# Edge data kept with each message, and round B run over the stored rows in source order

### Which function is being tuned?

```python
def _edge_weights(edge_attr, w1, b1, w2, b2):
    return jax.nn.relu(edge_attr @ w1 + b1) @ w2 + b2     # 48 -> 48 -> 320
...
sh1 = rhat * sqrt(3)                                       # 3 numbers for each edge
w = _edge_weights(edge_attr, fc0...)                       # round A
x = node_attr[dst]                                         # 16 features
msg_s = einsum('ei,eij->ej', x, wa) * inv
msg_v = einsum('ei,eij,ec->ejc', x, wb, sh1) * inv
out = seg_mean(concat([msg_s, msg_v]), src, N)             # 16 + 12 for each node
s0, v0 = batch norm of both parts of out
w = _edge_weights(edge_attr, fc1...)                       # round B
path_a = einsum('ei,eij->ej', s0[dst], wa)
path_b = einsum('eic,ec,eij->ej', v0[dst], sh1, wb) / sqrt(3)
msg = (path_a + path_b) / sqrt(NS + NV)
node1 = seg_mean(msg, src, N)                              # 16 for each node
```

### What was edited?

Round A now stores 86 floats for each edge instead of 32: the node number within the bin, the message (28 floats), the 3 numbers of `sh1`, the `dst` number and the 48 attributes. It loads `dst` and the attributes in a second layout for that, and ScalarE copies four fields into each row. Tiles 0 to 3 of a group go to one table and tiles 4 to 7 to another, each with its own bins; a group of the later stages is 512 rows of each. The sum after round A works on both halves of a group apart (VectorE joins twice as much, GpSimd does the additions to the node sums). Round B no longer runs over the edges in `dst` order: it reads the stored rows, gathers the `dst` rows from the table of the new node values with 8 indirect DMAs of 28 floats on GpSimd, turns the attributes with 8 fp32 matmuls against the identity, computes the messages as before, and sums them at once with one-hot matrices (4 tiles on VectorE, 4 on ScalarE). The messages of round B are not stored, the one-hot pick of rows and the sum stage after round B are gone, and so are the row numbers kept in memory between the rounds.

```diff
...
+VEC_AT, S_AT, SH_AT, DST_AT, ATTR_AT, ROW = 2, 14, 34, 37, 38, 86
+TURN_AT = ROW - 64
+SUM_W = 1 + NV * SH + NS
...
+    rows_d = [dram(f"rows{h}_d", ((GCAP + 1) * HALF, ROW)) for h in range(2)]
+    bin_d = dram("bin_d", (2 * 8 * P,), I32)
...
+                    sp.dma_start(dst_in[:, own, :], dst_cols[:, bass.ds(g * TPG, GPT * TPG)]).then_inc(R.ld_rest[u], 16)
+                    sp.dma_start(attr_in[:, own, :, :], attr_rows[bass.ds(it * 2 + u, 1), :, :].rearrange(
+                        "a p (s t c) -> p (a s) t c", s=GPT, t=TPG)).then_inc(R.ld_rest[u], 16)
...
+            def half_group(g, end):
+                sp.reg_mov(own_half, g)
+                sp.reg_alu(own_half, own_half, end, ALU.min)
+                return sp.snap(own_half, min_val=0, max_val=NG + NB)
+
+            def feed_back():
+                R = RB
+                ends = group_ends()
+                turns = sp.value_load(sum_turns[0:1, 0:1], min_val=TURNS - 2, max_val=STURNS - 2) + 2
 
                 def turn(it, first=False):
                     for s in range(GPT):
                         g = it * GPT + s
                         if not first:
-                            done = (g if n == 0 else turns * GPT + g) - (GPT - 1)
-                            sp.wait_ge(R.hot, done)
-                            sp.wait_ge(R.hot_too, done)
-                            sp.wait_ge(R.parted, done)
-                        sp.dma_start(srow[:, s, :, :], rows_d[bass.ds(g * EPG, EPG), :].rearrange("(p t) c -> p t c", t=TPG)
-                                     ).then_inc(R.ld[s], 16)
-
-                turn(0, n == 0)
+                            sp.wait_ge(R.rows_free, g - (GPT - 1))
+                            sp.wait_ge(R.hot_too, g - (GPT - 1))
+                            sp.wait_ge(R.turned, g - (GPT - 1))
+                        for h in range(2):
+                            at = half_group(g, ends[h])
+                            sp.dma_start(brow[:, s, 4 * h:4 * h + 4, :], rows_d[h][bass.ds(at * HALF, HALF), :].rearrange(
+                                "(p t) c -> p t c", t=4)).then_inc(R.ld[s], 16)
+
+                turn(0, True)
                 with sp.Fori(1, turns) as it:
                     turn(it)
 
-            feed(RA, h_parts, NS)
...
+                pool.wait_ge(R.row_put, g + 1)
                 pool.wait_ge(R.idx_ready, g + 1)
                 pool.sem_inc(paced, 1)
                 for t in range(TPG):
-                    pool.indirect_dma_start(out=rows_d, out_offset=bass.IndirectOffsetOnAxis(ap=ui[:, s, t:t + 1], axis=0),
-                                            in_=M[:, s % GPT, t, 0:ROW], in_offset=None).then_inc(R.scattered[s % GPT], 16)
-
-            def edges(R, tab, width, xcols):
+                    pool.indirect_dma_start(out=rows_d[t // 4], out_offset=bass.IndirectOffsetOnAxis(ap=ui[:, s % GPT, t:t + 1], axis=0),
...
+                def add(g, s, first):
+                    for h in range(2):
+                        at = pool.value_load(bin_sb[0:1, bass.ds(g + h * 8 * P, 1)], min_val=0, max_val=NB - 1)
+                        if h == 0:
+                            pool.wait_ge(R.joined, g + 1)
+                        if h or not first:
+                            pool.wait_ge(R.added, 2 * g + h)
+                        own = node_sum[:, bass.ds(at * (4 * SW), 4 * SW)]
+                        pool.tensor_tensor(own, own, node_new[:, s % 2, h, :], ALU.add).then_inc(R.added, 1)
...
+            def back():
+                R = RB
+                turns = pool.value_load(sum_turns[0:1, 0:1], min_val=TURNS - 2, max_val=STURNS - 2) + 2
+
+                def body(it, first):
+                    for s in range(GPT):
+                        g = it * GPT + s
+                        pool.wait_ge(R.ld[s], 32 * it + 32)
+                        if not first:
+                            pool.wait_ge(R.x_free, g - (GPT - 1))
+                        pool.sem_inc(paced, 1)
+                        for t in range(TPG):
+                            gather(bxg[:, s, t, 0:TAB], s_tab, brow[:, s, t, DST_AT:DST_AT + 1].bitcast(I32), R.gathered[s])
...
+                        for h in range(2):
+                            for m in range(4):
+                                for t in range(4):
+                                    last = pe.matmul(sides[s][:, h, m * 3 * SW:(m + 1) * 3 * SW], node_hot[:, s, 4 * h + t, m * P:(m + 1) * P],
+                                                     row_parts[:, s, 4 * h + t, :, :].rearrange("p q c -> p (q c)"),
+                                                     start=t == 0, stop=t == 3)
...
+                def turn_attr(g, s, it):
+                    pe.wait_ge(R.ld[s], 32 * it + 32)
+                    wait_past(pe, R.ea_copied, g)
+                    for t in range(TPG):
+                        half, k = slice(64 * (t // 4), 64 * (t // 4) + 64), t % 4
+                        last = pe.matmul(banks[1][half, k * P:(k + 1) * P], brow[:, s, t, TURN_AT:ROW], ident_sb[:, :], start=True, stop=True)
+                    last.then_inc(R.turned, 1)
+
+                def hidden(g, s):
+                    pe.wait_ge(R.ea_copied, g + 1)
+                    wait_past(pe, R.relu, g)
+                    pe.matmul(banks[0][:, :], w1_sb[1][:, :], bea[:, s % 2, :], start=True, stop=True).then_inc(R.hid, 1)
+
+                def weights(g, s, k, first=False):
+                    pe.wait_ge(R.relu, g + 1)
+                    if not (first and k < 2):
+                        pe.wait_ge(R.prod, 4 * g + k - 1)
+                    for j in range(2):
+                        half = slice(64 * j, 64 * j + 64)
+                        last = pe.matmul(wide[k % 2][:, j, 0:WN], bhT[half, s % 2, k * P:(k + 1) * P],
+                                         w2_sb[1][half, :], start=True, stop=True)
+                    last.then_inc(R.weights, 1)
+
+                def nodes(g, s, first):
+                    pe.wait_ge(R.hot, g + 1)
+                    pe.wait_ge(R.hot_too, g + 1)
+                    pe.wait_ge(R.parted, g + 1)
+                    if not first:
+                        pe.wait_ge(R.joined, g - 1)
+                    for h in range(2):
+                        for m in range(4):
+                            at = (4 * h + m) * 3 * NS
+                            for t in range(4):
+                                last = pe.matmul(pair[:, s % 2, at:at + 3 * NS], bhot[:, s % 2, 4 * h + t, m * P:(m + 1) * P],
+                                                 bparts[:, s % 2, 4 * h + t, :, :].rearrange("p q c -> p (q c)"), start=t == 0, stop=t == 3)
+                    last.then_inc(R.summed, 1)
+
+                def body(it, first, last):
+                    for s in range(GPT):
+                        g = it * GPT + s
+                        f = first and s == 0
+                        weights(g, s, 0, f)
+                        weights(g, s, 1, f)
+                        if not (last and s == GPT - 1):
+                            hidden(g + 1, (s + 1) % GPT)
+                        if not (last and s + 2 >= GPT):
+                            turn_attr(g + 2, (s + 2) % GPT, it + (s + 2) // GPT)
+                        weights(g, s, 2)
+                        weights(g, s, 3)
+                        if not f:
+                            nodes(g - 1, (s - 1) % GPT, first and s < 3)
...
+                def put_row(g, s, it):
 
                     act.wait_ge(R.ld_rest[s // GPT], R.rest * it + R.rest)
                     wait_past(act, R.scattered[s % GPT], 16 * TPG * (it * 2 + s // GPT))
-                    act.copy(M[:, s % GPT, :, 0], sd[:, s, 32:40]).then_inc(R.id_put, 1)
+                    own = M[:, s % GPT, :, :]
+                    act.activation(own[:, :, 0], sd[:, s, 32:40], ACT.Relu, bias=ones[:, 0:1])
+                    act.copy(own[:, :, SH_AT:SH_AT + SH], sd[:, s, 0:24].rearrange("p (t c) -> p t c", c=SH))
+                    act.copy(own[:, :, DST_AT].bitcast(I32), dst_in[:, s, :])
+                    act.copy(own[:, :, ATTR_AT:ROW], attr_in[:, s, :, :]).then_inc(R.row_put, 1)
...
+                def copy_attr(g, s, first=False):
+                    act.wait_ge(R.turned, g + 1)
+                    if not first:
+                        act.wait_ge(R.hid, g - 1)
+                    act.copy(bea[:, s % 2, :], banks[1][:, :]).then_inc(R.ea_copied, 1)
+
+                def relu(g, s, first=False):
+                    act.wait_ge(R.hid, g + 1)
+                    if not first:
+                        act.wait_ge(R.weights, 4 * g - 4)
+                    act.activation(bhT[:, s % 2, :], banks[0][:, :], ACT.Relu, bias=b1_sb[1][:, :]).then_inc(R.relu, 1)
+
+                def cast0(g, s, first):
+                    act.wait_ge(R.red, 4 * g + 4)
+                    if not first:
+                        act.wait_ge(R.summed, g - 1)
```

(199 more changed lines are left out.)

448 lines of the change are left out of this document (215 added, 233 removed).

### What did one profiled run look like?

The page is one execution under the profiler, slowest core; times in us unless marked ns, Lnnn a source line. Parts: engine busy times, 40 slices in busy tenths (PEclk is TensorE's granted clock), DMA queues, the critical chain, the costliest instruction groups (busy, mean ns, idle before and its releaser), DMA issues.

```text
span 24427.0 us, 490442 instructions
## 1 busy us (share of the span) xinstructions
PE 15670.4 (64%) x142725; PEld 8963.9 (37%) x142725; DVE 19190.6 (79%) x36705; ACT 9462.4 (39%) x21642; POOL 15697.5 (64%) x17811
## 2 busy tenths in 40 slices
PE   5234777777777777766664666666666666655554
PEld 2222333333333333346664222222222222224444
DVE  8116888888888888889999777777777777778888
ACT  1002333333333333379996111111111111129998
POOL 0774777777777777754442777777777777763333
PEclk6556888888888888877776666667666666665555
DMA  4222222222222222211111222222222222211111
GB/s 142 50 50 99 68 68 68 68 70 69 68 68 68 68 68 68 68 45 44 44 44 59 69 69 70 72 69 69 69 69 69 69 69 69 71 56 47 47 47 45
DMA packets 1282956, 1594.90 MB, mean 65 GB/s; under 512 B 617155, under 2 KB 1144643, under 8 KB 1172934
## 3 DMA queue, kind: packets, MB, share of 16 engines
q1 hardware_dynamic: 790964, 1271.19, 15.6%
q0 software_dynamic: 470464, 293.47, 5.3%
q10 hardware_dynamic: 21458, 29.44, 0.3%
HBM read 1267.70 MB, written 325.13 MB: 65 GB/s over the span
## 4 chain that ended last, share of the span: by engine, by line
POOL 29%; DVE 25%; issue 24%; DMA 7%; ACT 7%; PE 4%; DVEq 2%; POOLq 1%; ACTq 1%; SPq 0%
POOL rows_d L674 26%; DVE arena L1453 9%; DMA rows_d<-arena 6%; DVE arena L1531 5%; ACT arena L1136 4%; DVE arena L1441 4%; POOL arena L565 3%; PE wide L892 2%; DVE arena L1539 2%; ACT arena L1127 1%; DVEq L1536 1%; DVE arena L1461 1%; PE bank L872 1%; ACT arena L1131 1%; PE bank L881 1%
## 5 line engine op out<-in xcount | busy, mean ns | idle before, releaser
L674 POOL DMA_INDIRECT rows_d<-arena x13312 | 12768.9, 959 | 4551.3 <-issue 4084.0
L892 PE MATMUL wide<-w,arena 64*128 64x320 f32 x26624 | 6777.5, 601 | 4883.5 <-DVE arena L1441 4467.0
L1441 DVE TENSOR_TENSOR arena<-wide,arena 128x640 f32<-128x640 f32 x6656 | 5320.1, 820 | 610.9 <-PE wide L892 202.2
L1453 DVE TENSOR_REDUCE arena<-arena 128x40 f32<-128x640 f32 (+1 forms) x6656 | 5327.1, 811 | 430.2 <-DMA rows_d<-arena 400.2
L892 PEld LDWEIGHTS wide<-w,arena 64*128 64x128 f32 x26624 | 2640.1, 234 | 7993.0 <-DVE arena L1441 4738.6
L1068 ACT COPY arena<-arena 128x8 f32<-128x8 f32 x1664 | 341.3, 205 | 11338.6 <-DMA rows_d<-arena 11338.6
L1531 DVE TENSOR_SCALAR arena<-ids,arena 128x512 bf16<-128x512 f16 x10608 | 3539.0, 401 | 100.9 <-issue 94.7
L727 POOL TENSOR_TENSOR arena<-arena 128x232 f32<-128x232 f32 (+1 forms) x1768 | 1034.8, 585 | 3182.2 <-ACT arena L1127 3182.1
L872 PE MATMUL bank<-arena,w 128*128 128x512 f32 x3328 | 2809.7, 939 | 0.0
L1136 ACT ACTIVATE arena<-ids,arena 128x512 bf16<-128x512 f16 x3536 | 2352.1, 712 | 0.0
L937 PE MATMUL bank<-arena 128*128 128x87 bf16 (+1 forms) x28288 | 1524.5, 228 | 1216.3 <-DVE arena L1531 597.1
(11 more groups left out here) (184 smaller groups left out, 14258.3 us busy)
## 6 DMA issues: line engine op xcount, KB each, us to landing
arena<-in_attr SPq DMA_DIRECT2D x416, 1024.0 KB
arena<-rel SPq DMA_DIRECT2D x416, 1024.0 KB
arena<-rows_d SPq DMA_DIRECT2D x1768, 128.0 KB, 2.0
rows_d<-arena POOLq DMA_INDIRECT x13312, 2.1
arena<-side SPq DMA_DIRECT2D x416, 80.0 KB
arena<-s_parts SPq DMA_DIRECT2D x832, 21.0 KB
side<-arena SPq DMA_DIRECT2D x16, 1040.0 KB
z_tab<-arena ACTq DMA_DIRECT2D x49, 320.0 KB, 2.1
```

Of the source, the lines that this page charges most:

```text
L674: pool.indirect_dma_start(out=rows_d, out_offset=bass.IndirectOffsetOnAxis(ap=ui[:, s, t:t + 1], axis=0), in_=M[:, s % GPT, t, 0:ROW], in_ ...
L892: last = pe.matmul(wide[k % 2][:, j, 0:WN], hT[half, s % 2, k * P:(k + 1) * P], w2_sb[r][half, :], start=True, stop=True)
L1441: tt(prod[:, k % 2].rearrange("p t (j i) -> p t j i", i=I), wide[k % 2][:, :, 0:WN].rearrange("p t (j i) -> p t j i", i=I), xg[:, s % GPT, ...
L1453: red(M[:, s % GPT, k:TPG:4, out_at:out_at + J], prod[:, k % 2].rearrange("p t (j i) -> p t j i", i=I), AX, ALU.add).then_inc(R.red, 1)
```

### How long did it take before?

| | |
|---|---|
| median of 3 runs | 24478.16 us |
| profiled execution, its own time | 24428.75 us |
| span of its core | 24427.0 us |
| mean granted TensorE clock | 0.709 |
| TensorE matmuls / weight loads | 15670.4 us (64%) / 8963.9 us (37%) |
| VectorE | 19190.6 us (79%) |
| ScalarE | 9462.4 us (39%) |
| GpSimd | 15697.5 us (64%) |
| the chain that ended last | POOL 29%, DVE 25%, issue 24%, DMA 7%, ACT 7%, PE 4% |

### What happened to the run time?

New time over old: 0.9555, so faster.

The changed kernel took 23386.93 us (median of 3 runs, 23350.54 to 23388.92) against 24478.16 us before: ratio 0.9555, 95% interval 0.9532 to 0.9578, faster by 1,091 us. The prediction had said 24,100 us.

What follows compares the result with a forecast made beforehand. GpSimd bounds round B at 10.1 us a group; the merged loop takes 10.2 to 10.3 ms instead of 10.9. Less 0.35 ms in round A's sum, with 0.1 ms each way: net about 0.35 ms faster, 24,100 us, range 23,200 to 25,100.

Steps and rivals of the forecast that it cites:

- 0.6 to 0.7 ms won in round B: Round B and its sum, together 10.9 ms, become one loop of 884 groups taking 10.2 to 10.3 ms.
- 0.1 ms each way: Clearing two tables costs about 0.1 ms; dropping the split and store of parts gives 0.1 ms back.
- GpSimd stays as a floor of 10.1 us: New round B loop: GpSimd still issues 8 indirect DMAs a group, so 10.1 us a group stays, 8.9 ms.
- VectorE needs 11.3 us: New round B loop: VectorE has 10.2 us of work a group and about 1.1 us of waits on its own results.
- The turning of attributes adds 3.4 us of TensorE, and VectorE stalls on it, 11.5 to 11.7 us: New round B: turning, some 3.4 us between second and third weight matmuls, with only two buffers for VectorE; group 11.5 to 11.7 us.
- The sum after round A gets 0.35 ms longer, since the join doubles: Sum after round A: turns from ScalarE-bound to VectorE-bound, about 0.4 us more a group, 0.35 ms.
- Round A kept its time: Round A: stays bound by GpSimd's 8 indirect DMAs, with no longer time expected for wider rows.
- The forecast's strongest way to the slower side: Round B: turning costs 5 us or VectorE and TensorE fail to overlap; groups 12.8 us, kernel near 25,200 us; slower given 0.34.

### Why the gain was about three times the forecast

The kernel became 1,091 us faster where 0.35 to 0.4 ms was forecast (the forecast's own terms, 0.6 to 0.7 ms won in round B, 0.35 ms lost in the sum after round A and 0.1 ms each way, add up to 0.25 to 0.35 ms). The direction and the main mechanism, a sum moved under time that GpSimd needs anyway, were right; two terms of the sum were too dear, and a third came out near for the wrong reasons.

**The main cause.** The sum stage after round B is gone (one-hots from 21859.0 to 24336.4 us, 2.48 ms), and its work costs 0.9 ms inside round B: without the on-the-spot sum the changed kernel's span fell from 23348.8 to 22430.9 us (one execution). It is that cheap because GpSimd's 8 indirect DMAs hold a group at 10.0 us in any case (9.99 us a group with the sum left out), while VectorE, ScalarE and TensorE had time to spare there: ScalarE was busy 848.50 of 7,400 us of round B before, VectorE 5328.00. Round B's period rose only from 10.1 to 11.02 us. With 884 groups instead of 832 the new loop and the end take 9,829 us, where round B, its sum and the end took 11,002 us. The granted TensorE clock rose too (mean 0.709 before, 0.806 after), but TensorE did not set either stage before: in 7,000 us of round B the multiplies waited 40.5 us for its weights, and in the sum ScalarE was busy 2313.83 of 2,400 us.

**"GpSimd stays as a floor of 10.1 us": right.** Gathers took 0.945 us and scatters 0.959 us. It was a floor and not the limit: with 4 of 8 gathers left out the kernel took 23355.07 us, unchanged.

**"VectorE needs 11.3 us": near the measured 11.02 us by luck, wrong in both parts.** The prediction put 10.2 us of work and 1.1 us of waits; the trace has 8.9 us busy and 2.1 us idle, so two errors of about 1 us cancelled. The work was too high because durations of single rows were added up, while consecutive instructions of VectorE overlap in the trace: four one-hots at 0.403 us were taken as 1.6 us, and four took 1.21 us (989.2 us over 817 groups, at a mean duration of 0.364 us). The busy times of all its lines add up to 9.6 us a group, the engine's own to 8.9 us. The idle time was too low because reading a bin number into a register was given no price of its own: 0.85 and 0.64 us stand before the two additions, 1.53 us a group. In the sum stages before, the read stood ahead of the wait for the matmuls, and VectorE sat idle 0.14 us before an addition (121.3 us over 839 in the sum after round A). With both reads moved to before the join the kernel took 22487.31 us, 900 us less, the idle time before the additions fell to 0.29 us a group, and the period fell to GpSimd's 10.05 us. So VectorE's own chain set the period, and at least 0.97 us of the 11.02 us was these reads.

**"The turning of attributes adds 3.4 us of TensorE, and VectorE stalls on it, 11.5 to 11.7 us": the first step that failed.** The turning took 1.70 us a group (1385.7 us over 817 groups), half the estimate, which had gone by the columns and time of the hidden layer at a granted clock of 0.69; the new round B ran at 0.87, where the hidden layer itself took 1.43 us a group; even twice that is 2.9 us, so its time for a column did not carry over to these shorter matmuls. Above all VectorE hardly ever waited for weights (0.5 us in the whole run). With the turning done twice, 2.69 us a group, the kernel took 23361.34 us, unchanged. The 0.2 to 0.4 us that were added to VectorE's 11.3 us for this, and the 0.28 us of the 11.3 us that were not there, are 0.58 us on 884 groups (11.6 us, the middle of the forecast, against 11.02 us): 0.5 ms of missed gain.

**"The sum after round A gets 0.35 ms longer, since the join doubles": the second step that failed.** Its one-hots ran from 10597.2 to 13228.9 us before and from 10716.3 to 13354.4 us after, 2,632 and 2,638 us. The join did grow, from 507 to 870 ns, but the forecast counted the work that VectorE gains and left out what the same change takes from it: the addition of 471 ns goes to GpSimd. Three VectorE lines of the stage before (10700 to 13200 us, 839 groups: one-hots, addition, half of the joins), then two after (10900 to 13200 us, 771 groups: one-hots, half of the joins):

```profile
L1531 DVE TENSOR_SCALAR arena<-ids,arena 128x512 bf16<-128x512 f16 x5034 | 1678.9, 399 | 0.0
...
L1543 DVE TENSOR_TENSOR arena<-arena 128x116 f32 x839 | 395.4, 471 | 121.3
...
L1539 DVE TENSOR_REDUCE arena<-bank 128x116 f32<-128x348 f32 x420 | 213.1, 507 | 0.0
...
```

```profile
L1716 DVE TENSOR_SCALAR arena<-ids,arena 128x512 bf16<-128x512 f16 x4623 | 1750.5, 444 | 0.0
...
L1723 DVE TENSOR_REDUCE arena<-wide 128x232 f32<-128x696 f32 x385 | 334.8, 870 | 0.0
...
```

The one-hots also became slower, from 2.00 to 2.27 us for six. VectorE's busy time rose from 2.84 to 2.98 us a group, which used up the 0.14 us that it had idle, and the period stayed at 2.98 us. With the additions put back on VectorE the period rose to 3.61 us and the kernel took 23907.63 us, about 520 us more (one execution). This term is 0.35 ms of missed gain.

**Small terms.** Round A kept its time with rows of 344 bytes instead of 128 (8,450 and 8,457 us), as forecast: the scatters took 0.960 us either way. The start of round A moved by 112 us, and the clearing of the tables, which stands ahead of it, now has 198 transfers instead of 99; the forecast was 0.1 ms, and no run tested this apart. The batch norm between the stages, which no longer splits and stores parts, lost some 30 us, not 100.

The forecast's strongest way to the slower side, a turning of 5 us or VectorE and TensorE failing to overlap, did not arise: the turning took 1.70 us, VectorE's multiplies waited 0.5 us for weights in the whole run, and even 16 turning matmuls a group (2.69 us) left the period at 11.03 us. What a turning of 5 us would do was not run.

### What carries over to other kernels?

Where one engine's fixed cost holds a loop (here 8 indirect DMAs, 10 us a group), look for a later stage whose work the idle engines can do inside that loop: the stage's 2.5 ms fell to 0.9 ms, and to some 55 us once VectorE's register reads were covered (22487.31 us against 22432.65 us with the sum left out). When an engine's time for a new loop is added up from rows, use busy time over count and not the mean duration, and take off what the change moves away as well as adding what it brings. In this kernel a register read that addresses an operand was best placed ahead of a wait or behind queued work, not between two dependent instructions.

### What did the runs show of the hardware that was not expected?

A read of a number into a register on VectorE, between two dependent instructions, left the engine idle 0.85 and 0.64 us, 1.53 us a group with both. With the reads behind queued work, before the join, 0.29 us a group were left, and the two additions ran in one stretch of 0.59 us.

GpSimd's elementwise work slows VectorE's one-hots. A group of six in order of time, first with the additions on VectorE (GpSimd idle until 12002.09 us), then in the changed kernel and in the kernel before, both beside GpSimd's work in the same stretch (start, busy time, line):

```profile
12000.08 1.66 DVE L1702 TENSOR_SCALAR arena<-ids,arena 128x512 bf16<-128x512 f16 x6
...
```

```profile
12000.13 2.32 DVE L1716 TENSOR_SCALAR arena<-ids,arena 128x512 bf16<-128x512 f16 x6
...
11999.95 0.61 POOL L786 TENSOR_TENSOR arena<-arena 128x232 bf16<-128x232 f32 x1
12000.52 0.48 POOL L797 TENSOR_TENSOR arena<-arena 128x116 f32 x1
12001.35 0.43 POOL L797 TENSOR_TENSOR arena<-arena 128x116 f32 x1 [0.35 <-POOL arena L797]
...
```

```profile
11999.72 2.01 DVE L1531 TENSOR_SCALAR arena<-ids,arena 128x512 bf16<-128x512 f16 x6
...
11999.62 0.65 POOL L733 TENSOR_TENSOR arena<-arena 128x232 bf16<-128x232 f32 x1
...
```

Six took 1.66 us beside an idle GpSimd, 2.01 us beside one subtraction and 2.32 us beside a subtraction and two additions; a single one took 337 to 715 ns in the changed kernel. It is not the additions alone: in the kernel before, whose GpSimd did none, the longest one-hot of this stage took 710 ns. The reductions from PSUM kept 0.87 to 0.88 us either way. The Trainium skill, "SBUF — State Buffer", section "SBUF: two separate sides", says that VectorE and GpSimd share a pair of memory ports: a GpSimd instruction and a VectorE instruction in a performance mode with two ports, or with two inputs from SBUF while GpSimd reads SBUF, contend for it, and whichever starts first holds it to its end while the other is blocked. In which mode the one-hots ran no run here shows. The trace agrees as far as it goes: the longest one-hot is longer than the shortest by 0.38 us, no more than one GpSimd instruction of 0.43 to 0.62 us. With the additions on VectorE, GpSimd's subtractions fell beside VectorE's join and additions; from 11000 to 13500 us no one-hot was longer than 355 ns, and the additions, which have two inputs, took 278 to 753 ns; in the first 84 us of the stage single one-hots still took up to 715 ns.
